# Transformer block with routed experts on one core: routing of the first batch finished inside attention, a shorter dense stage in front of the expert tiles, routing and row sums cut into single steps

### What does this kernel compute?

```python
h = _layernorm(x) * (1 + ca) + sa
x = x + ga * attention(h)                 # 32 heads of 8, 8 key heads, causal
h = _layernorm(x) * (1 + cb) + sb
probs = softmax(h @ w_router)             # 16 experts
top_w, top_i = top_k(probs, 4)
top_w = top_w / sum(top_w)
moe = sum over the four e in top_i of top_w * (silu(h @ we1[e]) * (h @ we3[e])) @ we2[e]
shared = (silu(h @ ws1) * (h @ ws3)) @ ws2
x = x + gb * (shared / 5 + moe * 4 / 5)
```

### Which lines change?

1. *First block.* `output_pair` moves from steps 8 to 11 of group 14 to steps 6 to 9, the exponential of the routing from step 7 to step 6, and `ranks` of batch 0 from the start of the second block into step 9 of group 15. VectorE does `firsts` and `places` (now `totals`, `firsts`, `places`) before the barrier.
2. *Dense stage.* `FRONT` goes from 8 to 4 passes; the last stage has 12. ScalarE takes `high(q)` straight behind `shared_silu(q)`, and both `turned_x` of batch 1 stand together before `down(3)`. The two `router` calls of batch 1 move into iterations 0 and 1 of the tiles.
3. *Tile order.* `turned_g(i-1)` stands in front of `down_rows(i-2)` on TensorE, and `turned_out(i-1)` in front of `products_out(i-2)` on VectorE.
4. *Routing of batch 1* is spread: logits at iteration 2, the exponential on ScalarE at 3 (it was before the first tile), then one step an iteration from 4 to 15, with `ranks` at 9.
5. *Combine.* Its first operation goes to ScalarE (`combine_begin`), the other five are split over four iterations (58 to 89); in the last stage whole combines follow passes 7, 8, 9 and 11 to 14, and one stands behind the last.

```diff
-                        if group == GROUPS - 1 and s == 7:
+                        if group == GROUPS - 1 and s == 6:
                             act.wait_ge(lg_ready, 1)
                             act.activation(route[0].lg, route[0].lg, ACT.Exp).then_inc(lg_exp, 1)
...
-                    if group == GROUPS - 2 and 8 <= s < 12:
-                        output_pair(s - 8)
+                    if group == GROUPS - 2 and 6 <= s < 10:
+                        output_pair(s - 6)
...
+                    elif group == GROUPS - 1 and s == 9:
+                        route[0].ranks(pe, bank[lg_banks[0]][:, 2 * P:4 * P])
...
                 route[0].chosen(dve, chain.link)
+                route[0].counted(dve)
+                route[0].weights(dve, chain.link)
                 late_reciprocals(dve, 0)
+                route[0].totals(dve, chain.link, ranked, range(TC))
+                route[0].firsts(dve, chain.link, ranked)
+                route[0].places(dve, chain.link)
...
-        UP_BANKS, DOWN_BANKS = (0, 1), (2, 2, 2, 4)
+        UP_BANKS, DOWN_BANKS = (0, 1), (2, 2, 4, 6)
-        RANK_AT, FIRST_COMBINE = 4, TILES + 8
-        FRONT, STEPS_S = 2 * NS, NPASS * NS
+        LATE_COMBINE = [7, 8, 9, 11, 12, 13, 14]
+        RANK_AT, FIRST_COMBINE = 9, TILES + 11
+        FRONT, STEPS_S = NS, NPASS * NS
...
+                def combine_begin(n):
+                    b, j = n // TC, n % TC
+                    act.wait_ge(rows_in_s[n % NG], 16 * TOPK * (n // NG + 1))
+                    if n >= 2:
+                        act.wait_ge(combined, n - 1)
+                    act.activation(acc[:, n % 2, :], rows[n % NG][:, 0, :], ACT.Copy, scale=wts[:, b, j, 0:1]).then_inc(begun_s, 1)
...
                     if i + AHEAD_T < NTILE:
                         shifted_rows(i + AHEAD_T)
+                    if i == 3:
+                        act.wait_ge(lg_ready, 2)
+                        act.activation(route[1].lg, route[1].lg, ACT.Exp).then_inc(lg_exp, 1)
+                    if i >= FIRST_COMBINE - 1 and (i - FIRST_COMBINE + 1) % 4 == 0 and (i - FIRST_COMBINE + 1) // 4 < TC:
+                        combine_begin((i - FIRST_COMBINE + 1) // 4)
...
                 turned_x(pe, 3)
-                up(4)
+                turned_x(pe, 4)
                 down(3)
-                turned_x(pe, 4)
-                up(5)
-                down(4)
-                router(pe, 3)
-                up(6)
-                down(5)
-                router(pe, 4)
-                up(7)
-                down(6)
-                down(7)
                 for i in range(-AHEAD_T, NTILE + 2):
                     if 0 <= i < NTILE:
                         up_rows(i)
                     if i + AHEAD_T < NTILE:
                         turned_rows(i + AHEAD_T)
+                    if 1 <= i <= NTILE:
+                        turned_g(i - 1)
                     if i >= 2:
                         down_rows(i - 2)
-                    if 1 <= i <= NTILE:
-                        turned_g(i - 1)
-                    if i == RANK_AT:
-                        route[1].ranks(pe, bank[rank_banks[1]])
+                    if i in (0, 1):
+                        router(pe, 3 + i)
+                    elif i == RANK_AT:
+                        route[1].ranks(pe, bank[lg_banks[1]][:, 2 * P:4 * P])
...
-                    if i >= FIRST_COMBINE and (i - FIRST_COMBINE) % 4 == 0 and (i - FIRST_COMBINE) // 4 < TC:
-                        combine((i - FIRST_COMBINE) // 4)
+                    if FIRST_COMBINE <= i < FIRST_COMBINE + 4 * TC:
+                        combine_part((i - FIRST_COMBINE) // 4, (i - FIRST_COMBINE) % 4)
                 for q in range(FRONT, STEPS_S):
                     shared_mult(q)
                     if q > FRONT:
                         low(q - 1)
-                    if q == FRONT + NS:
-                        shared_sum(2)
-                    if q >= FRONT + 4:
-                        combine(TC + q - FRONT - 4)
+                    if q in (2 * NS, 3 * NS):
+                        shared_sum(q // NS - 1)
+                    if q in LATE_COMBINE:
+                        combine(TC + LATE_COMBINE.index(q))
                 low(STEPS_S - 1)
-                combine(TC + 4)
-                shared_sum(3)
-                for n in range(5, TC):
+                shared_sum(NPASS - 1)
+                for n in range(len(LATE_COMBINE), TC):
                     combine(TC + n)
```

More of the change, by code:

```diff
@@ L216, in best, with best_at, chosen @@
                 link(ins)
+            def best_at(self, dve, link, tiles):
                 settled(dve)
-                for j in range(TC):
+                for j in tiles:
                     ins = dve.max_index(top_i[:, j, :], self.top[:, j, :], self.lg[:, j, :])
                 link(ins)
+            def chosen(self, dve, link):
                 link(dve.tensor_copy(self.top_f, top_i[:]))
-            def chosen(self, dve, link):
                 dve.wait_ge(consts_s, 8)
@@ L242, in ranks, with totals @@
                 pe.matmul(to[:, P:2 * P], ones, hits, start=True, stop=True).then_inc(rank_full, 1)
-            def firsts(self, dve, link, psum_ranks):
[L246 to L250, removed]
+            def totals(self, dve, link, psum_ranks, tiles):
+                counts = psum_ranks[:, P:2 * P].rearrange("p (j e) -> p j e", e=E)
+                if 0 in tiles:
+                    link(dve.memset(self.upto[:, 0, :], 0.0))
+                    dve.wait_ge(rank_full, self.b + 1)
+                for j in tiles:
+                    link(dve.tensor_tensor(out=self.upto[:, j + 1, :], in0=counts[:, j, :], in1=self.upto[:, j, :], op=ALU.add))
+            def firsts(self, dve, link, psum_ranks):
                 link(dve.tensor_tensor(out=self.over, in0=self.upto[:, TC, :].unsqueeze(2).to_broadcast([P, E, TC]),
@@ L448, in router @@
         def router(pe, n):
[L449 removed]
+            half, to = (n - 1) % 2, bank[lg_banks[(n - 1) // 2]]
             if n <= 2:
@@ L458, in router @@
                 for c in range(DC):
-                    last = pe.matmul(bank[lg_bank][:, tile * E:(tile + 1) * E], h2[:, half, c, j * P:(j + 1) * P], wr_sb[:, c, :],
+                    last = pe.matmul(to[:, tile % TC * E:(tile % TC + 1) * E], h2[:, half, c, j * P:(j + 1) * P], wr_sb[:, c, :],
                                      start=(c == 0), stop=(c == DC - 1))
@@ L1584, in products_out, with combine_part, combine @@
                     dve.tensor_copy(yt[:, k % NY, :], bank[Y_BANKS[k % 2]][:, 0:D]).then_inc(y_copied, 1)
-                def combine(n):
+                def combine_part(n, part):
                     b, j = n // TC, n % TC
                     a = acc[:, n % 2, :]
-                    dve.wait_ge(rows_in_s[n % NG], 16 * TOPK * (n // NG + 1))
-                    link(dve.tensor_scalar(a, rows[n % NG][:, 0, :], wts[:, b, j, 0:1], None, ALU.mult))
-                    for r in range(1, TOPK):
-                        link(dve.scalar_tensor_tensor(out=a, in0=rows[n % NG][:, r, :], scalar=wts[:, b, j, r:r + 1], in1=a,
+                    if part == 0:
+                        dve.wait_ge(begun_s, n + 1)
+                    if part < TOPK - 1:
+                        link(dve.scalar_tensor_tensor(out=a, in0=rows[n % NG][:, part + 1, :], scalar=wts[:, b, j, part + 1:part + 2], in1=a,
                                                       op0=ALU.mult, op1=ALU.add))
-                    link(dve.tensor_tensor(out=a, in0=a, in1=gate[:, 1, b, :], op=ALU.mult))
-                    dve.wait_ge(shared_done, 4)
-                    dve.tensor_tensor(out=x_sb[:, n, :], in0=x_sb[:, n, :], in1=a, op=ALU.add).then_inc(combined, 1)
+                    else:
+                        link(dve.tensor_tensor(out=a, in0=a, in1=gate[:, 1, b, :], op=ALU.mult))
+                        dve.tensor_tensor(out=x_sb[:, n, :], in0=x_sb[:, n, :], in1=a, op=ALU.add).then_inc(combined, 1)
+                def combine(n):
+                    for part in range(TOPK):
+                        combine_part(n, part)
                 spread_sums(0)
@@ L1600, in _ @@
                 late_reciprocals(dve, 1)
-                route[0].firsts(dve, link, bank[rank_banks[0]])
-                route[0].places(dve, link)
                 residual(3)
@@ L1606, in _ @@
                 shared_mult(1)
-                route[0].experts(dve, link)
                 low(1)
```

102 lines of the change are left out of this document (58 added, 44 removed).

### What does the profiler show before the change?

The page is one execution under the profiler, slowest core; times in us unless marked ns, Lnnn a source line. Parts: engine busy times, 40 slices in busy tenths (PEclk is TensorE's granted clock), DMA queues, the critical chain, the costliest instruction groups (busy, mean ns, idle before and its releaser), DMA issues. The chain is left out here.

```text
span 831.7 us, 14406 instructions
## 1 busy us (share of the span) xinstructions
PE 726.1 (87%) x4894; PEld 432.2 (52%) x4894; DVE 604.7 (73%) x1126; ACT 457.0 (55%) x784; POOL 263.2 (32%) x350
## 2 busy tenths in 40 slices
PE   8659699999999999999999988878699998889761
PEld 7336344444444444444444454766578886667551
DVE  7538878989999999899998463664765557774267
ACT  4122157788777778777777656144456654443110
POOL 6300014323322232233332111473077037300643
PEclk9869679999999999999999988999999999999996
DMA  6657105355555444434551002942278567634313
GB/s 210 182 113 229 36 17 117 78 169 169 154 171 172 129 124 147 151 90 104 145 130 38 17 14 82 320 143 71 90 235 260 163 188 228 199 122 137 104 57 95
DMA packets 78890, 112.28 MB, mean 135 GB/s; under 512 B 15780, under 2 KB 59620, under 8 KB 76708
## 3 DMA queue, kind: packets, MB, share of 16 engines
q1 hardware_dynamic: 68884, 81.67, 35.2%
q0 software_dynamic: 9280, 29.11, 10.5%
q10 hardware_dynamic: 656, 0.59, 0.4%
HBM read 59.92 MB, written 50.99 MB: 133 GB/s over the span
## 5 line engine op out<-in xcount | busy, mean ns | idle before, releaser
L790 ACT ACTIVATE probs<-psum 128x1024 f32<-128x1024 f32 (+3 forms) x384 | 289.7, 816 | 125.3 <-PE psum L965 123.1
L1119 DVE TENSOR_REDUCE max_parts<-psum 128x8 f32<-128x1024 f32 (+2 forms) x192 | 235.2, 1225 | 58.6 <-PE psum L939 55.1
L979 PE MATMUL psum<-probs,v_aug 128*32 128x512 f32 (+3 forms) x1536 | 167.0, 508 | 0.3 <-POOL probs L663 0.3
L663 POOL TENSOR_SCALAR_AFFINE_SELECT probs<-probs 128x512 f32<-128x512 f32 x128 | 81.2, 634 | 262.2 <-ACT probs L790 262.2
L965 PE MATMUL psum<-qs,ks 64*128 64x512 f32 (+3 forms) x768 | 158.2, 411 | 2.3 <-ACT probs L790 1.9
L965 PEld LDWEIGHTS psum<-qs,ks 64*128 64x128 f32 x768 | 73.7, 190 | 128.8 <-ACT probs L790 112.5
L1126 DVE TENSOR_REDUCE max_parts<-psum 128x1 f32<-128x512 f32 x192 | 130.7, 681 | 0.0
L939 PE MATMUL psum<-km,qs 64*128 64x128 f32 (+2 forms) x704 | 93.3, 336 | 31.7 <-DMA km<-k_parts 20.9
L1456 PE MATMUL psum<-w_all,v_aug 128*128 x376 | 99.1, 386 | 2.8 <-DVE wmod_sb L1564 2.0
L939 PEld LDWEIGHTS psum<-km,qs 64*128 64x128 f32 x704 | 58.0, 192 | 55.0 <-DVE max_parts L1119 21.3
L951 PE MATMUL psum<-km,qs 64*128 64x512 f32 x192 | 85.1, 443 | 0.2
(11 more groups left out here) (172 smaller groups left out, 845.5 us busy)
## 6 DMA issues: line engine op xcount, KB each, us to landing
v_aug<-x_sorted SPq DMA_DIRECT2D x94, 128.0 KB, 2.3
y_sorted<-v_aug SPq DMA_DIRECT2D x94, 128.0 KB
km<-k_parts SPq DMA_DIRECT2D x62, 160.0 KB
x_sorted<-g_rows POOLq DMA_DIRECT2D x6, 1536.0 KB, 9.5
y_sums<-g_sign SPq DMA_DIRECT2D x32, 256.0 KB, 4.9
qs<-q_parts SPq DMA_DIRECT2D x62, 128.0 KB
ks<-k_parts SPq DMA_DIRECT2D x64, 64.0 KB
w_all<-in_L_ffn_we_dram SPq DMA_DIRECT2D x16, 256.0 KB, 5.8
```

The lines of the kernel that those rows point to most:

```text
L663: pool.affine_select(out=tile, in_=tile, compare_op=ALU.is_ge, fill=0.0, base=0, pattern=[[0, REP], [1, P]], channel_multiplier=-1).then_i ...
L790: act.activation(probs[s % (LAG + 1)][:, 2 * hh:2 * hh + 2, off:TT], psum[:, 2 * hh:2 * hh + 2, off:TT], ACT.Exp, scale=SCALE).then_inc(p_ ...
L979: last = pe.matmul(bank[sum_bank][32 * h:32 * h + 32, off:TT], v_aug[:, group, c, :], probs[s % (LAG + 1)][:, h, off:TT], start=(c == 0), ...
L1119: dve.tensor_reduce(out=max_parts[:, :, h0:h1, slice(*tiles), slot], in_=psum[:, wide_bank:wide_bank + 2, :].rearrange("p a (s w) -> p (a ...
```

### What were the times without the change?

| | |
|---|---|
| median of 3 runs | 837.43 us |
| the profiled execution | 833.49 us |
| its span, first to last instruction | 831.7 us |
| TensorE busy | 726.1 us, 87% of the span |
| VectorE / ScalarE / GpSimd busy | 73% / 55% / 32% |
| attention ends (barrier) | at 514.7 us |
| dense stage | 514.7 to 583.2 us |
| 94 expert tiles | 583.2 to 764.1 us |
| last eight dense passes and sums | 764.1 to 831.7 us |

### What was predicted before the run?

TensorE, busy 87% of the span, was taken as the bound, with time only in its waits. First tile -20.0, tiles -11.7, last stage +21.5 gave a span of 821.6 against 831.7, carried to 827.3 us; range 817 to 840.

### Did it help?

The kernel now needs 1.4% less time.

The changed kernel takes 827.14 us (median of 4 runs, 824.85 to 830.93). The kernel before took 838.84 us in the runs on the same chip. The ratio is 0.986 (95% interval 0.983 to 0.990), so the change is worth 11.7 us, about 1.4%. The forecast was 827.3 us. It came out right, but partly by luck: two errors in its tile stage cancelled, and its span was 1.8 us too short where its step from the span to the median was 1.9 too long.

A forecast was written before the change was run, and what follows sets the result against it.

The forecast's parts named there:

- Rival 4: Before the first tile: scatters slow down beside weight loads and VectorE; at 2.0 us each +22.1, 849.4 us; chance 0.07.
- rival 5: First block: places are not made in time, scatters start near 527 as before; +11.8, 839.1 us; chance 0.05.
- Pace: 94 x 1.689 = 158.8: Tile stage: each of 94 tiles takes 1.689 us, read from calm tiles as TensorE's own work; 158.8 us.
- Cold start: 1.7: Start of the tiles: after 12 idle us TensorE runs some 3.5 us at half clock, costing 1.7 us.
- Combines: the whole 11.9 goes: Tile stage: stalls of eight combines at 1.49 us vanish through the split, ScalarE's share and the new order; 11.9 us.
- routing 3.2: Tile stage: batch 1's routing pieces overrun at iterations 12, 13 and 15, leaving 3.2 of 8.0 us of waits.
- the exponential 1.3: Tile stage: the exponential with two table loads between tiles makes ScalarE late, costing 1.3 us.
- the drain 0.4: End of the tile stage: the new order shortens the drain by 1.4, leaving 0.4 of 1.8 us.
- rival 3: Tile stage: each of two ScalarE table switches costs double its 1.28 us; +2.6, 829.9 us; chance 0.08.
- Forecast 89.2: Last stage: four more passes at 5.94, a second sum pass +3.9, fewer final combines -5.9; 89.2 us against 67.7.
- Rival 1: Tiles and last stage: more routing, second sum pass and cold start are absorbed; -6, 821.3 us; chance 0.18.
- Rival 2: Tile stage: silu queues behind ScalarE's wait for gathered rows, so combine stalls return; up to +11.9, 839.2 us; chance 0.12.

The follow-up runs named there:

- run 2: Changed kernel with the old tile order, down product and wide copy in front of the turned g and its copy again: 835.98 us, 0.995 of before.
- run 5: Kernel before with only the new tile order, g turned and copied ahead of the down products and their results: 830.68 us, 0.989 of before.
- run 8: Changed kernel with batch 1's routers in the gap before the tiles, direct rounding in the last stage, and idle products around the routers: 796.58 us, 0.951 of before.
- run 3: Changed kernel with VectorE's part of each combine whole behind every fourth tile, first operation still on ScalarE: 834.95 us, 0.994 of before.
- run 6: Changed kernel with the last stage's high and low parts rounded in the same step, not one step later: 806.61 us, 0.963 of before.
- run 4: Changed kernel with both router calls of batch 1 moved from the first tiles into TensorE's gap behind the last dense pass: 816.56 us, 0.972 of before.
- run 7: Changed kernel with both routers in the gap before the tiles and direct rounding in the last stage: 799.54 us, 0.953 of before.

### Why was the prediction right, and where only its sum was?

**The sum.** The span was forecast to shorten by 10.1 us, to 821.6, and shortened by 8.3, to 823.4: the first tile came 1.4 late and the tiles took 0.5 more. The profiled execution, 1.7 longer than its span, lies 2.0 below its median, where the forecast carried over 1.8 and 3.9 from before, and that made up for the longer span. That 827.3 meets 827.14 within 0.2 is luck; what the stages bear out is the order of events and most of the terms.

**The start.** Right in order and nearly in size: `ranks` at 509.2 (509.4 forecast), VectorE last, the barrier at 516.8 (516.1), first load at 560.8 (559.6), first tile at 564.6 (563.2), TensorE done near 549.3 (550) and idle for 13.6 (12). From the first scatter to the last are 40.77 us, before 40.58. Rival 4 (slower scatters) falls, and so does rival 5. But the mean of 1.31 a step, from which the prediction argued that VectorE does no harm, hides single scatters. Steps of 1.26 to 1.30 are 28 of the 31, and the longest is 2.27, behind this one:

```profile
552.33 2.35 DVE L1577 TENSOR_TENSOR qs<-h_t,qs 128x1024 fp32r<-128x1024 f32 x2
553.55 1.97 POOL L1312 DMA_INDIRECT x_sorted<-xn,posi  x1 [0.30 <-issue]
```

In all eight traces with the changed start the scatter that begins with the second of these two operations (`late_low`) takes 1.97 instead of 0.96. In the two traces with the old start the longest, 1.41 and 1.42, runs into the first of them. In the changed kernel this is 1.0 us on the path to the first tile. No run moves `late_low`, so that it is the cause is not shown.

**The tiles.** Forecast 169.2, measured 169.7, and yet two terms were wrong, and a third was right with a wrong part in its reason:

- *Pace: 94 x 1.689 = 158.8.* It was 94 x 1.625 = 152.8, 6.0 less. The step that failed is "TensorE's own work" in the reading of the calm part. Of the 1.689, 0.06 was the share of a pause of some 0.24 at each fourth tile that belonged to the order of the instructions, as runs 2 and 5 show from both sides. The up products of 1.13 and 1.09 in the earlier trace rows stand at such tiles; those between them, not shown there, read 0.87.
- *Cold start: 1.7.* From the first up product to the fourth are 14.65 us. In run 8, at full clock and without routers, they are 4.05; with routers at the forecast 3.4, that leaves 7.2. The step that failed is "some 3.5 us at that level", which I read from one wait in the last stage, where large products follow. Here routers follow, and the clock stayed at 0.50 for 16 us. In run 8 the clock fell during the routers though no idle time stood right ahead of them, and it was back at 1.00 before the 20 idle products behind them ended.
- *Combines: the whole 11.9 goes.* Right: no wait is left at them. But the part given to the new order ("later still by about half a us") is not there: run 5 has 1.46 a combine with that order, against 1.49. The single operations and ScalarE do it (run 3).

The smaller terms: routing 3.2, measured 2.9 (steps of 2.75, 2.71 and 2.2 us where 1.625 is clean); the exponential 1.3, measured 1.85 (one step of 3.47); `ranks` 0.4, measured 0.8; the drain 0.4, measured 1.5. The first two tiles have no down product, which takes 0.8 off. The -6.0 of the pace and the +5.5 of the cold start cancelled, and that is luck.

**ScalarE's table loads.** The timeline of ScalarE, changed kernel:

```profile
581.40 1.28 ACT L1397 ACT_TABLE_LOAD   x1
582.70 0.31 ACT L1397 ACTIVATE g_rows<-g_rows 128x128 f32<-128x128 f32 x1
583.03 1.28 ACT L1370 ACT_TABLE_LOAD   x1
584.32 0.28 ACT L1370 ACTIVATE v_aug<-psum 128x128 f32<-128x128 f32 x1
```

From the first load to the next `silu` are 2.92 us: 1.28, 0.31, 1.28 and three gaps of about 0.02. The drain that the Trainium skill names (ScalarE: Activation LUTs, What ACT_TABLE_LOAD costs) isn't there, and rival 3 falls.

**The last stage.** Forecast 89.2, measured 89.1. The clean passes take 5.94, the second pass with a sum adds 3.8 (forecast 3.9), and one combine is left at the end. Two smaller errors cancel here too. Behind the first pass with a sum TensorE runs cold for longer than before: the next pass, which starts with the down product of 2.93 at 767.72, takes 8.68 where before it took 7.46. That makes this pair of passes 1.1 longer than forecast, and the end of the stage is shorter by about as much. What the forecast didn't ask is why a pass takes 5.94. It took that for a property of the stage, "since up, product, low part and down follow one another". Run 6 shows that it was the order of two operations: four passes were moved at 5.94 each into a stage that can run them at 4.21.

**Rivals 1 and 2.** Neither happened: the second sum pass cost what was forecast, and no `silu` waited for gathered rows.

**Where the gain went.** In the profiled executions the first tile and the tile stage gave 29.7 us, and the longer last stage took 21.4 back. By parts, from runs 2, 3 and 5: the order of a tile is worth 7 to 8 us, the single operations with one on ScalarE 11.7. Together that is some 20 of the tile stage, which shortened by only 11.2, so about 9 were lost again: the first three tiles, which now hold the routers and start cold, take 14.65 us for 4.05 before, and the exponential costs 1.85, while the spread of the routing gives some back. What is left of the change, places made early and passes moved, gave 18.5 at the start and cost these 9 and the 21.4 at the end. By this subtraction it was a loss of about 12 as it was placed; no run has these parts alone. With run 6's last stage (68.3) and run 4's routers the whole lies far below the kernel before as it stood. How much of that is due to the moved passes stays open: four of them at 4.21 still cost 16.8 of the 18.5 us won at the start, an estimate from run 6 and the changed kernel, and the kernel before with run 6's edit is the comparison that is missing.

### What carries over to other kernels?

Before work is moved to another stage, read what it costs per step there and where that comes from: the same pass ran in 4.2 us or in 5.9 by the place of two small operations. A pace read from the trace is not yet the engine's own work; if like instructions of one group have unlike lengths in a regular pattern, part of it belongs to the order. And where a wait for a DMA opens a gap, put into it what needs nothing from that DMA: two routers there were worth 10.6 us, nearly as much as the whole change.

### What did the runs show of the hardware?

- TensorE's granted clock went from 1.00 to 0.50 about 3 us into two routers of sixteen 128x16 products each, with the engine busy without a break (run 8). At 0.50 each takes 3.43 us instead of 1.70 to 1.85. In the kernel before, the same two routers stood singly between dense passes, at 563.86 and 570.60, and the clock stayed at 1.00 from 552 to 583. So busy time alone did not hold it in run 8. What does, these runs don't show.
- 32 indirect scatters took 40.6 to 40.8 us from first to last in nine of ten traces and 41.7 in run 7. Most steps are 1.26 to 1.30. In eight traces one scatter took 1.97 instead of 0.96, each time beside VectorE's `late_low` (`TENSOR_TENSOR` of 128x1024, 1.22 us); most other work of VectorE left them at 0.96.
- Turning g in front of the down product instead of behind it removed a pause of about 0.24 us at every fourth tile, in both kernels (runs 2 and 5). With the old order the weight load waits 0.31 us there for nothing that the profile shows, at the tiles where the code has a `reg_load`. So the pause seems to belong to TensorE's own queue and not to another engine, but that is argued, not shown.
